# One DMA queue for loads and stores: x first, then W in bursts between stores of one pair

**Profiler page.** One profiled execution on the slowest core, in us unless ns is written; L12 is line 12 of the kernel. 1 busy time (PEld: TensorE's weight loads), 2 busy tenths in 40 slices (PEclk: granted clock), 3 DMA queues, 4 the chain that ended last, 5 costly groups with the idle time before them and its releaser, 6 DMA issues.

```text
span 293.1 us, 2608 instructions; the slowest of 8 cores (284.3 to 293.1 us)
## 1 busy us (share of the span) xinstructions
PE 215.1 (73%) x828; PEld 158.2 (54%) x828; DVE 163.1 (56%) x138; ACT 37.2 (13%) x41; POOL 82.2 (28%) x44
## 2 busy tenths in 40 slices
PE   0068993755867887784998778888888899999940
PEld 0055872543645665562766556566555566767620
DVE  0015933335465666453666666666766776776770
ACT  2123330200210210301012012021012001100000
POOL 0269873130520402532021322352023222200000
PEclk9999996889799999977899999999999999999995
DMA  7999999999999999999999999999999999999994
GB/s 163 306 333 355 277 329 333 308 283 373 310 346 312 323 363 309 238 330 355 366 298 338 329 305 338 339 308 338 339 315 338 354 338 333 348 349 329 349 353 199
DMA packets 14125, 94.15 MB, mean 321 GB/s; under 512 B 1568, under 2 KB 1568, under 8 KB 4512
## 3 DMA queue, kind: packets, MB, share of 16 engines
q1 hardware_dynamic: 9936, 72.36, 74.1%
q10 hardware_dynamic: 4176, 21.63, 23.0%
HBM read 21.63 MB, written 72.35 MB: 321 GB/s over the span
## 4 chain that ended last, share of the span: by engine, by line
DMA 73%; DVE 8%; PE 7%; issue 6%; DVEq 1%; POOL 1%; ACTq 0%; ACT 0%; SPq 0%; POOLq 0%
DMA out<-stage 67%; DVE stage L223 8%; PE products L208 7%; DMA x_sb<-x 6%; POOL left_lo L185 1%; DVEq L90 1%; ACT left_hi L150 0%; ACTq L135 0%; ACTq L128 0%; DVEq L222 0%; DVEq L219 0%; SPq L119 0%; POOLq L184 0%; ACTq L146 0%
## 5 line engine op out<-in xcount | busy, mean ns | idle before, releaser
L223 DVE TENSOR_TENSOR stage<-products,x_sb 128x1024 f32<-128x1024 f32 x138 | 163.1, 1220 | 123.0 <-DMA out<-stage 88.7
L208 PE MATMUL products<-left_hi,w_lo 128*128 128x512 f32 x276 | 94.8, 426 | 66.6 <-DVE stage L223 47.3
L208 PEld LDWEIGHTS products<-left_hi,w_lo 128*128 128x128 f32 x276 | 49.4, 198 | 97.7 <-issue 91.0
L208 PE MATMUL products<-left_lo,w_hi 128*128 128x512 f32 x276 | 90.0, 409 | 0.0
L208 PE MATMUL products<-left_hi,w_hi 128*128 128x512 f32 x276 | 88.6, 403 | 0.0
L180 POOL TENSOR_TENSOR w_lo<-w_raw,w_hi 128x768 fp32r<-128x768 f32 x23 | 42.4, 1843 | 148.3 <-ACT w_hi L142 148.3
L208 PEld LDWEIGHTS products<-left_lo,w_hi 128*128 128x128 f32 x276 | 54.5, 197 | 12.6
L208 PEld LDWEIGHTS products<-left_hi,w_hi 128*128 128x128 f32 x276 | 54.3, 197 | 12.7
L185 POOL TENSOR_TENSOR left_lo<-x_sb,left_hi 128x1024 fp32r<-128x1024 f32 x17 | 40.2, 2374 | 25.5 <-ACT left_hi L150 25.5
L142 ACT ACTIVATE w_hi<-w_raw 128x768 fp32r<-128x768 f32 x23 | 19.4, 844 | 178.0 <-PE products L208 156.9
L150 ACT ACTIVATE left_hi<-x_sb 128x1024 fp32r<-128x1024 f32 x17 | 17.6, 1050 | 34.4 <-PE products L208 22.5
## 6 DMA issues: line engine op xcount, KB each, us to landing
out<-stage SPq DMA_DIRECT2D x69, 1024.0 KB, 11.8
x_sb<-x ACTq DMA_DIRECT2D x6, 2048.0 KB, 17.1
w_raw<-w ACTq DMA_DIRECT2D x23, 384.0 KB, 10.4
```

The lines of the kernel that those rows point to most:

```text
L208: done = nc.tensor.matmul(products[:, p % product_ring, cut], stationary, moving[:, s % LEFT_RING, cut], start=m == 0, stop=m == len(passe ...
L223: nc.vector.tensor_tensor(stage[:, c % STAGE_RING, m * rows:(m + 1) * rows], products[:, p % product_ring, :], x_sb[:, j, :], AluOpType.mu ...
```

**Starting point.**

| | before |
|---|---|
| time, median of 3 runs | 289.73 us |
| span of the profiled execution (slowest core) | 293.1 us |
| spans of the 8 cores | 284.3 to 293.1 us |
| TensorE, VectorE busy | 215.1 us, 163.1 us |
| ScalarE, GpSimd busy | 37.2 us, 82.2 us |
| stores (queue q1) | 72.36 MB, 74.1% of the span of 16 engines |
| loads (queue q10) | 21.63 MB, 23.0% |
| store of 1 MB, issue to landing | 11.8 us |
| share of DMA in the chain of waits that ended last | 73% |

**Computes.**

```python
# x: (4096, 24, 128) float32, W: (276, 128, 128) float32, one matrix for each pair of fields i < j
pairs = np.array(list(itertools.combinations(range(F), 2)), dtype=np.int32)
pi, pj = (pairs[:, 0], pairs[:, 1])
xi = x[:, pi, :]
xj = x[:, pj, :]
p = jnp.einsum('bpe,pef->bpf', xi, W) * xj      # (4096, 276, 128)
```

**Patch.** x comes one field at a time (24 loads of 512 KB, 4 KB in each partition) and W in 17 loads of eight pairs (512 KB; the last has ten pairs). Everything goes through the one queue of SyncE: first all of x with the first two W loads among it, then the stores, now one pair each (512 KB) from eight slots, with one W load ahead of every eighth store. W is split two pairs at a time instead of six, the ring of left sides has two slots instead of three, and W's raw ring has four slots of eight to ten pairs. The order of the pairs and the arithmetic are the same.

```diff
+PARCEL = 2
+LOAD = 8
+LOAD_RING = 4
+AHEAD = 2
+SPLIT_RING = 4
+LEFT_RING = 2
+STAGE_RING = 8
+DMA_SCRATCH = 1024
...
+def weight_loads(n_pairs):
+
+    n = n_pairs // LOAD
+    return [(k * LOAD, (k + 1) * LOAD if k < n - 1 else n_pairs) for k in range(n)]
+
+
+def load_order(pairs, fields, loads):
+
+    order, seen, k = [], set(), 0
+    for p, (i, j) in enumerate(pairs):
+        for f in range(min(i, j) // BLOCK * BLOCK, fields):
+            if f not in seen:
+                seen.add(f)
+                order.append(("x", f))
+        if k < len(loads) and p == loads[k][0]:
+            order.append(("w", k))
+            k += 1
+    order += [("x", f) for f in range(fields) if f not in seen]
+    return order
...
         @block.sync
         def _(sp):
-            for c in range(n_pieces):
-
-                sp.wait_ge(multiplied, (c + 1) * PIECE)
-                sp.dma_start(out[c], stage[:, c % STAGE_RING, :]).then_inc(stored[c % STAGE_RING], 16)
+            def load_w(k):
+                a, b = loads[k]
+                if k >= LOAD_RING:
+
+                    sp.wait_ge(w_lo_ready, loads[k - LOAD_RING][1] // PARCEL)
+                sp.dma_start(w_sb[:, k % LOAD_RING, :(b - a) * emb],
+                             w[a * emb * emb:b * emb * emb].rearrange("(e n) -> e n", e=emb)
+                             ).then_inc(w_loaded[k], 16)
+
+
+            for what, n in order:
+                if what == "x":
+                    sp.dma_start(x_sb[:, n, :], x[n]).then_inc(x_loaded[n], 16)
+                elif n < AHEAD:
+                    load_w(n)
+            load_at = {loads[k - AHEAD][0]: k for k in range(AHEAD, len(loads))}
+            for p in range(n_pairs):
+                if p in load_at:
+                    load_w(load_at[p])
+
+                sp.wait_ge(multiplied, p + 1)
+                sp.dma_start(out[p], stage[:, p % STAGE_RING, :]).then_inc(stored[p % STAGE_RING], 16)
...
         @block.vector
         def _(dve):
+            seen = set()
             for p, (_, j) in enumerate(pairs):
-                c, m = divmod(p, PIECE)
-                if m == 0 and c >= STAGE_RING:
-
-                    dve.wait_ge(stored[c % STAGE_RING], 16 * (c // STAGE_RING))
-
-
+                if p >= STAGE_RING:
+
+                    dve.wait_ge(stored[p % STAGE_RING], 16 * (p // STAGE_RING))
+                if j not in seen:
+                    seen.add(j)
+                    dve.wait_ge(x_loaded[j], 16)
                 dve.wait_ge(products_ready, p + 1)
-                nc.vector.tensor_tensor(stage[:, c % STAGE_RING, m * rows:(m + 1) * rows],
-                                        products[:, p % product_ring, :], x_sb[:, j, :],
-                                        AluOpType.mult).then_inc(multiplied, 1)
+                nc.vector.tensor_tensor(stage[:, p % STAGE_RING, :], products[:, p % product_ring, :],
+                                        x_sb[:, j, :], AluOpType.mult).then_inc(multiplied, 1)
```

More of the change, by code:

```diff
@@ L55, in slot_pairs @@
     return pairs
[L58 to L67, removed]
+def weight_loads(n_pairs):
[12 more added lines that the diff above has]
+    order += [("x", f) for f in range(fields) if f not in seen]
     return order
 def pair_products(nc, x, w, out):
[L73 to L77, removed]
+    fields, emb, rows = x.shape
+    pairs = slot_pairs(fields)
+    n_pairs = len(pairs)
+    assert emb == P and rows % BANK == 0 and out.shape[0] == n_pairs and n_pairs % PARCEL == 0
     cuts = rows // BANK
     product_ring = BANKS // cuts
-    lefts = []
-    last_pair = []
+    n_parcels = n_pairs // PARCEL
+    loads = weight_loads(n_pairs)
+    load_of = [k for k, (a, b) in enumerate(loads) for _ in range(a, b)]
+    order = load_order(pairs, fields, loads)
+    lefts, first_pair, end_pair = [], [], []
     for p, (i, _) in enumerate(pairs):
@@ L85, in pair_products @@
             lefts.append(i)
-            last_pair.append(p)
-        last_pair[-1] = p
-    order = split_order(pairs)
+            first_pair.append(p)
+            end_pair.append(p)
+        end_pair[-1] = p + 1
+    starts = {p: s for s, p in enumerate(first_pair)}
+    side_of = [s for s in range(len(lefts)) for _ in range(first_pair[s], end_pair[s])]
     with ExitStack() as ctx:
@@ L92, in pair_products @@
         sem = lambda name: ctx.enter_context(nc.semaphore(name))
-        x_sb = sb("x_sb", [P, n_blocks * BLOCK, rows])
+        x_sb = sb("x_sb", [P, fields, rows])
+        widest = max(b - a for a, b in loads)
+        w_sb = sb("w_sb", [P, LOAD_RING, widest * emb])
         left_hi = sb("left_hi", [P, LEFT_RING, rows], F32R)
         left_lo = sb("left_lo", [P, LEFT_RING, rows], F32R)
-        w_raw = sb("w_raw", [P, RAW_RING, PARCEL * emb])
         w_hi = sb("w_hi", [P, SPLIT_RING, PARCEL * emb], F32R)
         w_lo = sb("w_lo", [P, SPLIT_RING, PARCEL * emb], F32R)
-        stage = sb("stage", [P, STAGE_RING, PIECE * rows])
+        stage = sb("stage", [P, STAGE_RING, rows])
         products = ctx.enter_context(nc.psum_tensor("products", [P, product_ring, rows], F32))
-        x_loaded = [sem(f"x_loaded{b}") for b in range(n_blocks)]
-        w_loaded = [sem(f"w_loaded{r}") for r in range(RAW_RING)]
+        x_loaded = [sem(f"x_loaded{f}") for f in range(fields)]
+        w_loaded = [sem(f"w_loaded{k}") for k in range(len(loads))]
         w_hi_ready = sem("w_hi_ready")
@@ L137, in split_w @@
             def split_w(k):
-                act.wait_ge(w_loaded[k % RAW_RING], 16 * (k // RAW_RING + 1))
+                act.wait_ge(w_loaded[load_of[k * PARCEL]], 16)
                 if k >= SPLIT_RING:
                     act.wait_ge(products_ready, (k - SPLIT_RING + 1) * PARCEL)
-                nc.scalar.activation(w_hi[:, k % SPLIT_RING, :], w_raw[:, k % RAW_RING, :],
+                nc.scalar.activation(w_hi[:, k % SPLIT_RING, :], weights(k * PARCEL, PARCEL),
                                      ACT.Copy).then_inc(w_hi_ready, 1)
[L145 to L151, removed]
@@ L154, in _ @@
[L154 to L171, removed]
+            for p in range(n_pairs):
+                if p in starts:
+                    split_left(starts[p])
+                if p % PARCEL == 0:
+                    split_w(p // PARCEL)
@@ L173, in _ @@
         @block.gpsimd
         def _(pool):
[L177 to L181, removed]
-                                            AluOpType.subtract).then_inc(w_lo_ready, 1)
[L183 to L187, removed]
+            for p in range(n_pairs):
+                if p in starts:
+                    s = starts[p]
+                    pool.wait_ge(left_hi_ready, s + 1)
+                    nc.gpsimd.tensor_tensor(left_lo[:, s % LEFT_RING, :], x_sb[:, lefts[s], :],
+                                            left_hi[:, s % LEFT_RING, :].bitcast(F32),
+                                            AluOpType.subtract).then_inc(left_lo_ready, 1)
+                if p % PARCEL == 0:
+                    k = p // PARCEL
+                    pool.wait_ge(w_hi_ready, k + 1)
+                    nc.gpsimd.tensor_tensor(w_lo[:, k % SPLIT_RING, :], weights(p, PARCEL),
+                                            w_hi[:, k % SPLIT_RING, :].bitcast(F32),
+                                            AluOpType.subtract).then_inc(w_lo_ready, 1)
@@ L189, in _ @@
         @block.tensor
         def _(pe):
-            for p, (i, _) in enumerate(pairs):
-                k, s = p // PARCEL, lefts.index(i)
+            for p in range(n_pairs):
+                k, s = p // PARCEL, side_of[p]
+                if p in starts:
+                    pe.wait_ge(left_lo_ready, s + 1)
                 if p % PARCEL == 0:
                     pe.wait_ge(w_lo_ready, k + 1)
-                if p == 0 or pairs[p - 1][0] != i:
-                    pe.wait_ge(left_lo_ready, s + 1)
@@ L245 @@
     slots = slot_pairs(fields)
+    loads = weight_loads(len(slots))
     place = {}
@@ L254 @@
     places = [[place[field[i], field[j]] for i, j in slots] for field in orders]
-    w_of = [np.ascontiguousarray(w[at].reshape(-1, PARCEL, emb, emb).transpose(0, 2, 1, 3)).reshape(
-        -1, emb, PARCEL * emb) for at in places]
+    w_of = [np.concatenate([np.ascontiguousarray(w[at[a:b]].transpose(1, 0, 2)).reshape(-1) for a, b in loads])
+            for at in places]
     in_maps = []
@@ L272 @@
         r, g = divmod(c, PAIR_GROUPS)
-        got = res.results[c]["out"].reshape(len(slots) // PIECE, emb, PIECE, rows)
-        out[r * rows:(r + 1) * rows, places[g]] = got.transpose(3, 0, 2, 1).reshape(rows, len(slots), emb)
+        out[r * rows:(r + 1) * rows, places[g]] = res.results[c]["out"].transpose(2, 0, 1)
     return out
```

34 lines of the change are left out of this document (15 added, 19 removed).

**Effect.** Slower: a run takes 0.63% more time than it did.

| | before | after |
|---|---|---|
| time, median of 11 runs each | 289.75 us | 291.51 us |
| ratio after/before, 95% interval | | 1.0063 (1.0046 to 1.008) |
| span of the profiled execution (slowest core) | 293.1 us | 290.3 us |
| spans of the 8 cores | 284.3 to 293.1 us | 283.8 to 290.3 us |
| DMA, mean over the span | 321 GB/s | 324 GB/s |

The change made the kernel 0.6% slower. The ratio is what counts; where an execution showed a lower granted clock on a die and took longer for it, it is left out of the ratios.

The account below looks back on a forecast made before the run. Data movement was taken to bound the kernel nearly everywhere: 46 us of loading + 209 of stores + 25 of remaining W + 3 of tail = 283 us of span, less 3.4 us, so 280 us, range 272 to 293.

Parts of the forecast that it names:

- Data movement bounds the kernel: Nearly whole kernel: data movement is the limit; VectorE's longest idle time, 88.7 us, awaits stores; DMA engines busy from 10 us.
- The load phase ends at 46 us, and the stores follow without a hole: Start: x and two W loads, 13.63 MB, end at 46 us; products already staged let stores follow without a gap.
- Stores run at 346 GB/s, 209 us in all: After the loads: 72.35 MB of stores, alone except for 0.5 MB bursts, run at 346 GB/s and need 209 us.
- The remaining 8.0 MB of W take 25 us, at the 324 GB/s of loads alone: W loads among the stores: 8.0 MB priced at 324 GB/s, the rate of a stretch with loads alone, need 25 us.
- 3 us of tail: End of the kernel: 3 us added to the span after loads, stores and remaining W.
- The time is 3.4 us below the profiled span: Whole kernel: before's profiled span is 3.4 us above its time, so 283 us of span becomes 280 us of time.
- Small packets: Stores, in the rival only: in 4 KB packets with bursts between, they keep 323 GB/s and take 224 us.
- the rival: Stores keep the mixed stretch's 323 GB/s, 224 us, time near 294.5 us; no own chance given, slower overall 0.20.
- the W term: W loads among the stores: the 25 us forecast for the remaining 8.0 MB at 324 GB/s.

**Why the prediction was wrong.**

The forecast was 280 us, 3.4% faster; measured were 291.51 us, 0.6% slower, inside the range and on the other side.

**The main cause of the change being slower, and not a little faster, is the size of the transfers.** The change halves each store (1 MB to 512 KB, 8 KB to 4 KB in a partition) and quarters each load of x (2 MB to 512 KB, 16 KB to 4 KB). With only these sizes put back, the change takes 0.9926 of the kernel before; as it was made it takes 1.0063, and 1.0062 on the same chip as the 0.9926. The sizes cost 1.4%, 4.0 us at 294.3 us, and turn a gain of 0.7% into a loss of 0.6%. Given to the kernel before alone, they make it 0.7% slower.

The traces of the change with small and with large transfers show roughly where. Up to 60 us both move 18.5 MB per core, so the loads of x show no price. From 60 to 250 us the small ones move 332.0 GB/s and the large ones 335.3, which is 0.6 MB or about 1.8 us. At the end, where the last stores land and the DMA share falls from 0.9 to 0.1, the small ones take 5.8 us and the large ones 3.3. The end of the kernel before grows too when it is given the small transfers, to 4.4 us from 3.1 and 3.5 in its two profiles. These are means of eight cores of one execution each. By these traces it is the stores that count; packets, the doubled number of transfers and the eight single slots in place of four double ones were not separated.

**The main cause of the missing gain is the price of the W bursts, the 0.5 MB loads of W in line between the stores.** With one of TensorE's three passes, so that TensorE has slack, the kernel took 293.64 us, and 263.81 us with all W loads but the first four left out: 6.95 MB cost 29.8 us. The same loads on a second queue bring the change to 0.9982.

The steps of the forecast:

- *Data movement bounds the kernel.* Right in the main: the DMA share from 100 to 150 us was 1.01 before and is 1.03 after. The 88.7 us of VectorE's waiting for a slot are the total of 53 waits, the longest 6.2 us, and not one wait. One pass of TensorE in place of three still gains 0.9%, so TensorE is not wholly out of it.
- *The load phase ends at 46 us, and the stores follow without a hole.* Right. The change moves 192 GB/s in the first 10 us and 334 from 10 to 45, together 13.6 MB, and 399 GB/s from 45 to 50 us at a share of 0.98.
- *Stores run at 346 GB/s, 209 us in all.* Right for stores alone: with all W loads but the first four left out, and one pass of TensorE, they held 350 GB/s from 60 to 250 us, 207 us for 72.35 MB. The Trainium skill (HBM Reference, Specifications (TRN2)) gives each of two cores that stream together about 358 GB/s, and a core by itself about 425. The trace is near the first, with 350 GB/s where only stores ran on all cores; the second was not run, though the high stretches of the mix reach 412.
- *The remaining 8.0 MB of W take 25 us, at the 324 GB/s of loads alone.* This step failed. Bursts between stores cost 29.8 us for 6.95 MB, at that price 34.3 us for 8.0 MB (an estimate from these two kernels): the term was 9.6 us too small. A rate read from a stretch with one direction does not price bytes that interrupt the other. The rate of the change swings between 242 and 412 GB/s with the engines full, on all cores together, and without the bursts it is flat.
- *3 us of tail.* This term was taken over from the kernel before and is too small by some 2 us (an estimate): the end described above takes 5.4 us in the first profile of the change and 3.1 us in that of before.
- *The time is 3.4 us below the profiled span.* The reading was wrong. Wherever the time of a profiled execution is known, it is 1.5 to 1.7 us above its longest span. The execution of before with a span of 293.1 us stood for some 294.7 us, not for the 289.73 us it was set beside: single executions, and chips, differ by more than the effect looked for (289.75, 290.44, 294.28 and 294.64 us for the kernel before). That is 5.0 us of pace. It did not turn the forecast: 283 us of span beside 293.1 is 3.4% faster as well. That the subtraction also turned a sum of the slower pace into one of the faster pace was luck.
- *Small packets* stood only in the rival, at 294.5 us, as stores that keep the 323 GB/s of the mixed stretch. The rate did not stay there: the eight cores of the change moved 337 GB/s from 60 to 250 us. The small transfers deserved a term of their own, as they moved the time by 1.4%.

The sum is best checked at the pace of the profile of before, which is about that of the chip where the kernel before took 294.28 and 294.64 us. There the forecast's 283 us of span would be 284.6 us of time, and the change took 296.35: some 11.7 us more, of which the W term has 9.6. With the measured terms, 45 us of loading, 207 of stores, 34 of W, 5 of tail and 1.6 from span to time make 292.6 us, near the 293.64 of the change with one pass of three on that chip. With all three passes it took 2.7 us more. The price of W in the sum comes from runs with one pass; with all three and the W loads left out TensorE set the pace in the profiled execution, at a clock of 0.84, so it could not be measured there.

Open: why one pass of TensorE instead of three brings the change from 1.0062 to 0.9974 although the DMA engines are full in both. So is the mechanism of the bursts: that the rate is high until the reads have landed and low for some 8 us behind them is shown, what holds the stores is not. The large transfers were not tried without the bursts, so how much of the bursts' price goes with the small transfers is open too. Nor were the smaller splits of W and the shorter rings put back alone; they are part of the 0.7% that the order gains.

**What to carry to other kernels.**

A change of order that also cuts the transfers smaller is two changes; time the sizes by themselves first, since here they cost more than the order gained. Where the engines of DMA are full, price a direction by what its bytes cost in the mix, by leaving them out with the compute engines held light in both runs, and not by the rate of a stretch in which they run alone. Many small stores can cost most at the very end, so look at how long the last bytes trail off. Set a sum of spans beside a span of the same execution, and take only ratios to the time.

**What the runs showed of the hardware that was not expected.**

- With stores alone all eight cores hold 350 to 353 GB/s each from 60 to 250 us; with one 0.5 MB read burst to eight stores, 331 to 337, reads included, and the rate of the slowest core swings from 415 to 281 GB/s.
- The swing runs in step on all eight cores (389 to 408 GB/s from 75 to 80 us, 266 to 288 from 80 to 85) and fades: slices of 415 and 281 GB/s near 60 us, 351 and 309 near 200 us. It is the same with stores of 1 MB and loads of x of 2 MB (388 and 276 GB/s in neighbouring slices near 70 us).
- With 4 KB rows the engines book more time than with 8 and 16 KB rows for fewer bytes (means of eight cores: share 1.03 and 332 GB/s, 1.00 and 335), and the last stores trail off for 5.8 us against 3.3.
- The kernel after with the W loads left out ran at a granted clock of 0.84 to 0.85 on all cores in its profiled execution of 272.53 us, with TensorE as its limit; its other execution took 268.38 us. With a third of TensorE's work it took 263.81 us, on a chip where the kernel before is 1.3% slower.
- One kernel bound by data movement took 289.75, 290.44, 294.28 and 294.64 us in four sessions, and the ratio of the change to it was 1.0063 and 1.0062 in the two in which both ran.
